# Grouped attention of a decoder on one core: one score pass, row softmax, turned probabilities

## The diff under test

The scores are made once, in three terms, with queries along partitions (`LONG` has two banks, `SHORT` one). `maxima` reads these; `exps` takes each row's maximum as its bias and returns the row's sum with it, in four instructions of one head and one half. `inverses` divides four numbers per partition and step. `normalise_probs` (POOL) multiplies the probabilities by them, in place. `turn_probs` (PE) transposes them in six products by the identity into two banks; `turned_high` (ACT) and `turned_low` (DVE) split them. `values` multiplies split probabilities by split values in three terms. `o_high` reads the bank of `values` itself, and `o_low` moves from POOL to DVE. Values are split ahead of the loop (`v_high`, `v_low`; the latter is new on DVE). `shifts`, `sums`, `spread`, `copy_spread`, `inverse_high`, `split` and `divide` are gone, and the constants and loads that they used. Turning runs 2 steps behind the scores (LT), values 3 (LV), projection 4 (PO).

```diff
-    PV, PD, PO = 4, 5, 7
-    OR = 4
-    P1_LONG, P1_SHORT, P2_LONG, P2_SHORT, PIECE, AV, SPREAD, OUT = range(8)
+    LT, LV, PO = 2, 3, 4
+    OR, PR = 3, 3
+    LONG, SHORT, TURN0, TURN1, PIECE, AV, OUT = (0, 1), 2, 3, 4, 5, 6, 7
 
...
+        seed = sb("seed", [P, S], BF16)
         kH, kL = sb("k_high", [P, 2, T], F32R), sb("k_low", [P, 2, T], F32R)
-        v = sb("v", [P, NT, NKV * P])
+        vH, vL = sb("v_high", [P, NT, NKV * P], F32R), sb("v_low", [P, NT, NKV * P], F32R)
...
+        nmax, rsum, inv = sb("nmax", [P, 2, 2, 2]), sb("rsum", [P, 2, 2, 2]), sb("inv", [P, 2, 2, 2])
+        prob = sb("prob", [P, PR, SC * 2])
+        room = prob.rearrange("p r k -> p (r k)")[:, 0:2 * KD * NKV * P].rearrange("p (w k n) -> p w k n", w=2, k=KD)
+        wk, wv = room[:, 0], room[:, 1]
+        ptH, ptL = sb("probT_high", [P, 2, SC * 2], F32R), sb("probT_low", [P, 2, SC * 2], F32R)
...
+        def normalise_probs(e, n):
+
+            e.wait_ge(s_inv, n + 1)
+            long, short = heads(prob[:, n % PR, 0:2 * S]), heads(prob[:, n % PR, 2 * S:3 * S])
+            over = lambda t, w: inv[:, n % 2, :, t:t + 1].to_broadcast([P, 2, w])
+            e.tensor_tensor(short, short, over(0, P), ALU.mult).then_inc(s_nrm, 1)
+            e.tensor_tensor(long, long, over(1, S), ALU.mult).then_inc(s_nrm, 1)
...
-            for n in range(N + PD):
+            for n in range(N + 1):
                 for i in of_step.get(n - 1, ()):
                     add(e, i)
-                if 0 <= n - PD < N:
-                    o_low(e, n - PD)
+                if 0 <= n - 1 < N:
+                    normalise_probs(e, n - 1)
...
+                if c == 3 and 1 <= p < NP:
+                    wo_low(e, p)
...
-                if t >= 4:
-                    e.wait_ge(s_vc, t - 3)
+                if t >= 6:
+                    e.wait_ge(s_vl, t - 3)
                 a = slice(t * P, (t + 1) * P)
-                three(ps[:, V_BANKS[t % 4], :], [(hH[:, k, a], hL[:, k, a], wvH[:, k, :], wvL[:, k, :])
+                three(ps[:, V_BANKS[t], :], [(hH[:, k, a], hL[:, k, a], wvH[:, k, :], wvL[:, k, :])
                                                  for k in range(KD)]).then_inc(s_v, 1)
...
             def scores(n):
                 p, b = n // B, n % B
+                g, a = p // 4 % 2, b * S
...
+                e.wait_ge(s_ms, n + 1)
+                short = heads(ps[:, SHORT, 0:S])
+                for j in range(2):
+                    mm = three(short[:, j, :], [(qH[:, p % 2, j, a:a + P], qL[:, p % 2, j, a:a + P],
+                                                 kH[:, g, a:a + P], kL[:, g, a:a + P])], first=False)
+                mm.then_inc(s_sc, 1)
+                e.wait_ge(s_ml, n + 1)
+                long = heads(ps[:, LONG[n % 2], :])
+                for j in range(2):
+                    mm = three(long[:, j, :], [(qH[:, p % 2, j, a + P:a + S], qL[:, p % 2, j, a + P:a + S],
+                                                kH[:, g, a:a + S], kL[:, g, a:a + S])], first=False)
+                mm.then_inc(s_sc, 1)
+
+            def turn_probs(s):
+                e.wait_ge(s_nrm, 2 * s + 2)
...
+                    e.wait_ge(s_tl, 2 * s)
+                long, short = heads(prob[:, s % PR, 0:2 * S]), heads(prob[:, s % PR, 2 * S:3 * S])
+                first, second = heads(ps[:, TURN0, :]), heads(ps[:, TURN1, 0:S])
                 for j in range(2):
...
+                    e.transpose(first[:, j, 0:P], short[:, j, :], core.ident[:])
+                    mm = e.transpose(first[:, j, P:S], long[:, j, 0:P], core.ident[:])
+                mm.then_inc(s_pt, 1)
+                for j in range(2):
+                    mm = e.transpose(second[:, j, :], long[:, j, P:S], core.ident[:])
+                mm.then_inc(s_pt, 1)
 
             def values(s):
                 p, b = s // B, s % B
                 g = p // 4
+                e.wait_ge(s_tl, 2 * s + 2)
                 if s >= 1:
...
+                    e.wait_ge(s_ol, s)
+                out = heads(ps[:, AV, :])
+                first, second = ([heads(w[:, s % 2, at]) for w in (ptH, ptL)]
+                                 for at in (slice(0, 2 * S), slice(2 * S, 3 * S)))
+                keys = lambda t: (vH[:, 2 * b + t, g * P:(g + 1) * P], vL[:, 2 * b + t, g * P:(g + 1) * P])
+                three(out, [(*keys(0), *first)], last=False)
+                three(out[:, :, P:S], [(*keys(1), *second)], first=False, seeded=False).then_inc(s_av, 1)
 
...
+            e.wait_ge(s_vl, NT)
             for n in range(N + PO):
-                if n % 2 and 0 <= n - 3 < N:
-                    sums((n - 3) // 2)
+                new = [*of_step.get(n, ())]
                 if n < N:
...
+                    scores(n)
+                for i in new[:1]:
                     piece(i)
+                if 0 <= n - LT < N:
+                    turn_probs(n - LT)
+                if 0 <= n - LV < N:
+                    values(n - LV)
                 if 0 <= n - PO < N:
                     project(n - PO)
-                for i in [*of_step.get(n, ())][1:]:
+                for i in new[1:]:
                     piece(i)
...
+            def mask_long(n):
                 if n >= 2:
...
+                    e.wait_ge(s_ex, 2 * (n - 1))
+                e.activation(heads(ps[:, LONG[n % 2], :]), seed[:, None, :].to_broadcast([P, 2, S]),
+                             ACT.Copy).then_inc(s_ml, 1)
+
+            def mask_short(n):
+                if n >= 1:
+                    e.wait_ge(s_ex, 2 * n - 1)
+                e.activation(heads(ps[:, SHORT, 0:S]), seed[:, None, P:S].to_broadcast([P, 2, P]),
+                             ACT.Copy).then_inc(s_ms, 1)
...
             def exps(n):
...
+                if n >= PR:
+                    e.wait_ge(s_pt, 2 * (n - PR + 1))
+                if n >= 2:
+                    e.wait_ge(s_inv, n - 1)
+                for t, bank, at in ((0, ps[:, SHORT, 0:S], 2 * S), (1, ps[:, LONG[n % 2], :], 0)):
+                    e.wait_ge(s_max, 2 * n + t + 1)
+                    w = (t + 1) * P
+                    for j in range(2):
+                        ins = e.activation(prob[:, n % PR, at + j * w:at + (j + 1) * w], bank[:, j * w:(j + 1) * w],
+                                           ACT.Exp, bias=nmax[:, n % 2, j, t:t + 1],
+                                           accum_out=rsum[:, n % 2, j, t:t + 1])
+                    ins.then_inc(s_ex, 1)
+
+            def turned_high(s):
                 if s >= 2:
...
+                    e.wait_ge(s_av, s - 1)
+                e.wait_ge(s_pt, 2 * s + 1)
+                e.activation(ptH[:, s % 2, 0:2 * S], ps[:, TURN0, :], ACT.Copy).then_inc(s_th, 1)
+                e.wait_ge(s_pt, 2 * s + 2)
+                e.activation(ptH[:, s % 2, 2 * S:3 * S], ps[:, TURN1, 0:S], ACT.Copy).then_inc(s_th, 1)
 
             def o_high(s):
...
+                e.wait_ge(s_av, s + 1)
...
+                e.activation(oH[:, s % OR, :], ps[:, AV, :], ACT.Copy).then_inc(s_oh, 1)
...
+            for n in range(N + LV):
                 for i in of_step.get(n - 1, ()):
                     high(i)
...
+                if n + 1 < N:
+                    mask_long(n + 1)
+                if n < N:
+                    exps(n)
+                if 0 <= n - LT < N:
+                    turned_high(n - LT)
+                if n + 1 < N:
+                    mask_short(n + 1)
+                if 0 <= n - LV < N:
+                    o_high(n - LV)
...
+                if c == 2 and 1 <= p < NP:
+                    wo_high(p)
...
             def maxima(n):
...
                 if n >= 2:
...
+                    e.wait_ge(s_ex, 2 * (n - 1))
+                e.wait_ge(s_sc, 2 * n + 1)
+                e.tensor_reduce(nmax[:, n % 2, :, 0], heads(ps[:, SHORT, 0:S]), AX.X, ALU.max,
+                                negate=True).then_inc(s_max, 1)
+                e.wait_ge(s_sc, 2 * n + 2)
+                e.tensor_reduce(nmax[:, n % 2, :, 1], heads(ps[:, LONG[n % 2], :]), AX.X, ALU.max,
+                                negate=True).then_inc(s_max, 1)
+
+            def inverses(n):
+                e.wait_ge(s_ex, 2 * n + 2)
+                if n >= 2:
+                    e.wait_ge(s_nrm, 2 * (n - 1))
+                e.reciprocal(inv[:, n % 2], rsum[:, n % 2]).then_inc(s_inv, 1)
+
+            def turned_low(s):
+                e.wait_ge(s_th, 2 * s + 1)
+                e.tensor_tensor(ptL[:, s % 2, 0:2 * S], ps[:, TURN0, :], ptH[:, s % 2, 0:2 * S].bitcast(F32),
+                                ALU.subtract).then_inc(s_tl, 1)
+                e.wait_ge(s_th, 2 * s + 2)
+                e.tensor_tensor(ptL[:, s % 2, 2 * S:3 * S], ps[:, TURN1, 0:S],
+                                ptH[:, s % 2, 2 * S:3 * S].bitcast(F32), ALU.subtract).then_inc(s_tl, 1)
+
+            def v_low(t):
+                e.wait_ge(s_vh, t + 1)
+                e.tensor_tensor(vL[:, t, :], ps[:, V_BANKS[t], :], vH[:, t, :].bitcast(F32),
```

(32 more changed lines are left out.)

246 lines of the change are left out of this document (25 added, 221 removed).

## The program it belongs to

```python
h = _rmsnorm(hidden_states, ln1_w)                  # B, S, H = 4, 256, 256
q = (h @ Wq).reshape(B, S, NH, HD)                  # NH = 32 query heads, HD = 128
k = (h @ Wk).reshape(B, S, KVH, HD)                 # KVH = 4 key and value heads
v = (h @ Wv).reshape(B, S, KVH, HD)
q = _rope(q, pos)
k = _rope(k, pos)
k = jnp.repeat(k, rep, axis=2)                      # rep = 8
v = jnp.repeat(v, rep, axis=2)
scores = jnp.einsum('bqhd,bkhd->bhqk', q, k) / jnp.sqrt(jnp.float32(HD))
scores = jnp.where(causal[None, None], scores, jnp.float32(-1000000000.0))
attn = jax.nn.softmax(scores, axis=-1)
o = jnp.einsum('bhqk,bkhd->bqhd', attn, v).reshape(B, S, NH * HD) @ Wo
x = resid + o
```

## Where the time went without the edit

| | before |
|---|---|
| median of three runs | 1519.9 us |
| profiled execution | 1517.0 us, span 1515.2 us |
| grouped attention, first to last work | about 699 to 1210 us |
| its 64 steps, first score product of the first and of the last step | 732.4 to 1179.2 us |
| PE busy, share of the span | 1322.7 us (87%) |
| DVE busy | 957.4 us (63%) |
| ACT busy | 791.7 us (52%) |
| POOL busy | 619.5 us (41%) |
| mean granted TensorE clock | 0.941 |

### Its profile

One profiled execution on the slowest core, in us unless ns is written; L12 is line 12 of the kernel. 1 busy time (PEld: TensorE's weight loads), 2 busy tenths in 40 slices (PEclk: granted clock), 3 DMA queues, 4 the chain that ended last, 5 costly groups with the idle time before them and its releaser, 6 DMA issues. The chain is left out here.

```text
span 1515.2 us, 23771 instructions
## 1 busy us (share of the span) xinstructions
PE 1322.7 (87%) x8591; PEld 982.0 (65%) x8591; DVE 957.4 (63%) x1625; ACT 791.7 (52%) x1590; POOL 619.5 (41%) x556
## 2 busy tenths in 40 slices
PE   5787688798899578886789999999999779999998
PEld 4664455543487345434567777777777668888887
DVE  5773865478645688854777777777787564343444
ACT  2554114264432256673577767777878444444442
POOL 5110101101154521203556766766665445555553
PEclk8999878899999779987899999999999979999999
DMA  2000400200000100002000000000000033323231
GB/s 71 2 2 1 113 2 0 72 34 0 1 1 2 39 2 2 2 1 82 14 8 15 22 22 15 22 22 15 15 22 8 8 103 107 120 98 121 97 121 52
DMA packets 29379, 55.17 MB, mean 36 GB/s; under 512 B 6490, under 2 KB 16154, under 8 KB 29188
## 3 DMA queue, kind: packets, MB, share of 16 engines
q1 hardware_dynamic: 29284, 53.91, 11.1%
HBM read 52.58 MB, written 1.21 MB: 36 GB/s over the span
## 5 line engine op out<-in xcount | busy, mean ns | idle before, releaser
L2643 DVE TENSOR_TENSOR e_act<-e_gated,ps 128x512 f32<-128x512 f32 x66 | 45.4, 688 | 158.0 <-POOL e_gated L2448 158.0
L1876 POOL TENSOR_TENSOR a_raw<-a_prod 128x512 f32<-128x512 f32 x72 | 99.2, 1378 | 51.8 <-DVE a_prod L2280 51.8
L1881 POOL TENSOR_TENSOR a_q_low<-a_raw,a_q_high 128x512 fp32r<-128x512 f32 x64 | 82.8, 1294 | 87.4 <-ACT a_q_high L2140 87.4
L2277 DVE TENSOR_TENSOR a_prod<-ps,a_rot 128x512 f32<-128x512 f32 x72 | 49.7, 691 | 93.9 <-PE ps L1925 93.7
L2448 POOL TENSOR_TENSOR e_gated<-e_gate,e_wb 128x512 f32<-128x512 f32 x66 | 85.1, 1290 | 49.9 <-ACT e_gate L2569 44.4
L2148 ACT ACTIVATE a_shift<-ident,a_nmax 128x128 bf16<-128x128 f32 x256 | 81.9, 390 | 32.4 <-DVE a_nmax L2289 31.8
L1885 POOL TENSOR_TENSOR a_o_low<-a_o,a_o_high 128x512 fp32r<-128x512 f32 x64 | 82.7, 1293 | 37.5 <-ACT a_o_high L2191 35.6
L2439 POOL TENSOR_TENSOR e_we_low<-e_we,e_we_high 128x768 fp32r<-128x768 f32 x33 | 60.8, 1844 | 89.7 <-ACT e_we_high L2574 85.3
L1643 DVE SCALAR_TENSOR_TENSOR m_acc<-ps,m_conv_w,m_acc 128x1020 f32<-128x1020 f32 (+2 forms) x60 | 76.0, 1274 | 30.3 <-ACT m_acc L1563 28.9
L1397 PE MATMUL ps<-m_ln_T,m_win 128*128 128x512 f32 x192 | 88.1, 614 | 4.2 <-DMA m_win<-in_m_winT 3.5
L2569 ACT ACTIVATE e_gate<-ps 128x512 f32<-128x512 f32 x66 | 39.3, 597 | 93.2 <-PE ps L2502 93.1
(11 more groups left out here) (440 smaller groups left out, 4242.4 us busy)
## 6 DMA issues: line engine op xcount, KB each, us to landing
e_wb<-token_weights SPq DMA_DIRECT2D x32, 512.0 KB, 4.0
e_we<-in_experts SPq DMA_DIRECT2D x33, 384.0 KB, 3.1
a_wq<-in_a_wq SPq DMA_DIRECT2D x16, 256.0 KB, 2.8
a_wo<-in_a_wo SPq DMA_DIRECT2D x16, 256.0 KB, 2.7
m_win<-in_m_winT SPq DMA_DIRECT2D x2, 1024.0 KB, 8.9
nf_pickU<-in_nf_pickU SPq DMA_DIRECT2D x1, 1152.0 KB
...
```

Source lines behind the costliest of these rows:

```text
L1876: e.tensor_tensor(raw[:, i % 2, :], prod[:, i % 2, 0, :], prod[:, i % 2, 1, :], ALU.add).then_inc(s_raw, 1)
L1881: e.tensor_tensor(low_part, raw[:, i % 2, :], high_part.bitcast(F32), ALU.subtract).then_inc(s_xl, 1)
```

## A guess before measuring

PE's streamed columns were taken as the bound, 5.91 us a step, 6.25 with keys and waits. From 1517.0 us: loop -53, first steps -4, start +8, end -14, giving 1454 us; range 1434 to 1492.

## Measured

Change in run time: -4.2%.

The changed kernel takes 1459.93 us (median of four runs, 1456.94 to 1463.95), the kernel before 1522.11 (1519.86 to 1530.45): ratio 0.9584, 95% interval 0.9536 to 0.9631. Forecast were 1454 us and a range of 1434 to 1492. The profiled execution took 1462.34 us (span 1459.6), 54.7 less than that of before.

A forecast was written before the change was run, and what follows sets the result against it.

The forecast's parts named there:

- its own signs: Whole stage: PE 93 to 97% busy at clock 1.00, step 6.0 to 6.5 us, other stages within 2 us.
- PE's columns: Loop: the columns PE streams bound the kernel; its work per step falls from 6.90 to 5.91 us.
- The loop's -57: Loop: 53 us saved by steps of 6.25 us instead of 7.09, and 4 more in the first four steps.
- 0.18 us a step for waits: Loop: allowance for waits added to PE's 5.91 us and the keys' 0.16, as before the change (0.19).
- the keys' price: Six loop steps with a piece of keys: 1.7 us each from waits on DVE, POOL and ACT, 0.16 a step.
- DVE's sum: Loop: DVE's work adds up to 5.64 us a step, only 0.27 us below PE's 5.91.
- The start: Ahead of the loop: first maxima come 8 us later, because DVE gets eight low parts of the values.
- Nothing hides them: Ahead of the loop: DVE's eight low parts of the values, 5.2 us, are not hidden by other work.
- The end: After the last scores: one chain of 15 us to the last residual instead of 29.2, 14 us saved.
- Hand-overs: Rival, loop: shorter lags make four engines block each other, step 6.8 us, total 1489 us; chance 0.17.
- DVE behind POOL: Rival, loop: every reciprocal on DVE is held for 1.1 us, step 7.0 us, total 1501 us; chance 0.10.
- The clock: Rival, loop: PE granted only 1.2 GHz for a share of it; 1566 us at share 0.3; chance 0.05.

The follow-up runs named there:

- e5: Changed kernel with the probabilities turned twice in each step, twelve transposes for six: 1489.0 us, 0.980 of the kernel before; ordinary step 6.57 us.
- e4: Changed kernel with two plain float32 products per step for the values in place of six split ones: 1466.4 us, 0.964 of the kernel before; ordinary step 6.10 us.
- e12: Changed kernel with values rounded first, residual's rows split around the first maxima, keys' piece right behind the queries' in the short scores' bank: 1439.9 us, 0.950 of before.
- e8: Changed kernel with DVE taking the long maxima twice in each step: 1458.7 us, 0.961 of the kernel before; ordinary step 5.93 us.
- e1: Changed kernel with ACT rounding the values ahead of a query piece before the loop: 1452.1 us, 0.951 of the kernel before.

## Review

### Why the prediction was right

By its own steps, from the profiled executions:

| term | forecast | measured |
|---|---|---|
| first to last maxima (loop and first steps) | -57 | 445.97 to 390.47: -55.5 |
| start of the stage to the first maxima | +8 | 35.3 to 43.4: +8.1 |
| last maxima to the end | -14 | 28.5 to 16.7: -11.8 |
| stage | -63 | -59.2 |

Between -59.2 and the execution's -54.7 lie 4.5 us outside the stage: it began 2.8 us later, the stages behind took 0.8 more, and 1.0 lies outside the span. By its own signs, the mean step was to be 6.0 to 6.5 us and is 6.20 (390.47 over 63); and no other stage was to change by more than 2 us, which can't be told from one profile, since the changed kernel's own stage began at 701.3 and at 704.5 us.

- **PE's columns were right**, and e5 and e4 show them to be the cause, since PE's added 0.67 and 0.20 us come back whole in the step: 5.91 with 66 pieces in 64 steps, 5.87 with one a step, 5.90 measured. Inside it the transposes and the values take 1.72 together (forecast 1.70); e5's 0.67 for six transposes bears out the 0.66.
- **The loop's -57 owes something to luck.** I left 0.18 us a step for waits that ordinary steps don't have, 11 us too much. Against it, a piece of keys was priced at 1.7 us beyond PE's work where it was 2.5, 5 us in all; the first four steps took 22.8 us and not 4 times 5.2, 2 us; and some 4 us more of PE's own work stand in the ordinary step (5.90, not 5.87) and in the six pieces of keys, of which the mean of 66 in 64 counts only a part. Both reasons given for the keys' price are in the trace: PE waits for DVE's rotation (about 1 us forecast, 1.0 lost) and, through POOL and ACT, for the next masks (0.7 forecast, 1.2 lost in two steps). e12, which takes all three waits out and puts one of 0.47 us in, brings the price to 0.7.
- **DVE's sum was 0.25 too high** (5.64; e8 gives 5.32, and with 66/64 rotations 5.39): I took durations of 0.69 for the low part and the residual, which take 0.60 of DVE, and 0.17 for a reciprocal that takes 0.11. "DVE has only 0.27 to spare" was wrong. I had used spacings for PE and mixed the two for DVE.
- **The start was right in size and wrong in part.** The 8.1 us are, roughly, 10.1 of DVE waiting for ACT and 4.8 of low parts, less some 5.5 that DVE waited there before (it was busy 15.9 of the 21.4 us from 711.0) and the 1.0 by which the residual's rows went from 5.6 to 4.6; e1 takes 6.7 of them away by ACT's order alone. "Nothing hides them" missed that the values' rounding stood behind the queries'.
- **The end**: the chain was to be 15 us, and the last residual ended 17.8 after the first product of the last scores (1134.04). The projections of three earlier steps stand ahead on PE and the residual sits between DVE's row statistics; the last projection waits 0.87 us for it.
- **The rivals.** Hand-overs are not seen in ordinary steps. DVE behind POOL is refuted: 64 reciprocals took 165 to 179 ns, never 1.1 us. The Trainium skill's rule (SBUF — State Buffer, Who interferes with whom), that a DVE instruction with one SBUF input and outside the two-port modes does not contend, holds for them; the same section counts `tensor_scalar` among those that can enter such a mode, and the residual's rows, which are of that kind, went from 0.34 to 1.15 us beside POOL's work; that they ran in such a mode no run here shows. The clock stayed at 1.00 in the loop, even with twelve transposes (e5): the Trainium skill's rule on transposes (TensorE: Matmul & The Clock Gate, Part 4) does not decide anything with 1.3 us of them in 6.57.
